# A decoder layer on eight cores: mixing-stage matmuls zero-padded to the full array, 16 warm-up matmuls, mixing rows normalised ahead of the wait for the own rows

## The chip, the cores and the metric

The kernel runs on the eight NeuronCores of one Trainium2 chip, two dies of four cores each. Every core computes one batch row of the layer, and no core waits for another inside the program. The metric is the device time of the slowest core in microseconds (us), as the median over several executions. A profile is one execution with the hardware profiler on. Its page shows the slowest core, and the trace holds all eight.

## What is computed

One layer in float32 over x of shape (8, 256, 128), in three residual parts. Only the first is touched by the change:

```python
xl = layernorm(x)
xx = xl + b_a * miu_x                       # b_a: the row before, less this row
h = tanh(xx @ A)                            # A is 128x160, so h is 2048x160
h = h.reshape(5, 2048, 32)                  # a plain reshape of memory, over all of the batch
miu = einsum('smk,skc->smc', h, Bp) + lam   # Bp is 5x32x128
x5 = xl + b_a * miu                         # five mixed inputs: w, k, v, r, g
w = td_miu + tanh(w_in @ tdA) @ tdB         # tdA 128x64, tdB 64x128
k = k_in @ Wk.T * exp(min(w, 0)); v = v_in @ Wv.T; r = r_in @ Wr.T
g = tanh(g_in @ Wg1) @ Wg2                  # Wg1 128x160, Wg2 160x128
y = wkv6(r, k, v, w, u)                     # a recurrence over 256 rows, by halves here
x = x + (groupnorm(y) * g) @ Wo.T
```

After it come cross-attention over 512 context rows (eight heads whose output is folded back by a reshape) and a mixture of 16 experts, four per row, with two shared ones.

## The kernel before

Each core holds 256 rows as two tiles of 128. Because of the plain reshape, the five slices of `h` that a core needs come from other rows than its own. So the host gives each core two sets of rows: `xmix`, the few rows from which it computes its slices of `h` (the "mixing rows", three tiles), and `xnat`, its own 256 rows. The engines run five instruction streams written out by hand, tied by semaphores, each in the order of its source lines.

SyncE (`sp`, L296 to L306) issues nearly all loads in one queue: `xmix`, `early` (identity, shift matrix, `A` and columns of constants), `xnat`, `bp`, `proj` (the weights of the first part), `ints`, `post`, `ctxT`, and six pieces of expert weights. GpSimd (POOL) loads `turn`, five register values that say where in `hT` each slice begins.

TensorE (PE) starts with `warm(10, 7)` at L908: ten bf16 matmuls of 512 columns on a zero tile. Then, in order: it reads `turn` (L914); transposes three mixing tiles and multiplies them by the shift matrix (L921, L923); computes `xx @ A` in three groups with `coefficients` (L930 for columns 0 to 127 of `A`, L931 for the last 32) with the transposes of the own rows (L936) between; and then runs the mixing stage. There `miu(p)` (L942) multiplies `bp` (32 partitions) by a slice of `hT`; L949 and L953 are the two halves of `w_in @ tdA` (64 columns), L958 is `tdB` (64 rows), L960 and L962 are r and k. After that `level(j)` (L978) runs the recurrence by halves in levels 0 to 7, each level waiting for DVE and POOL to decay `rp` and `kq`; L988, L991, L993, L998, L1005, L1008, L1012, L1013 and L1018 are matmuls set between levels.

VectorE (DVE) takes row statistics (`row_stats` L519, `mean_variance` L523, `with_eps` L528), waits for POOL's reciprocal root (`norm_rstd`, L325), and normalises (`normed`, L541). Before the change its order is: statistics of the mixing rows, wait for `d_x`, statistics of the own rows, and between those the normalisation of the mixing rows. Then `mix_input` (L572), the copy of own rows (L581), `dx` (L584), and per slot `mix_in` (L590) and the sum `x5` (L596); the column means of `Wv` (L601, L603); `kq` (L606), which starts the levels.

ScalarE (ACT) copies the transposed mixing rows (L385), computes the tanh of `h` in three groups of five instructions (`tanh_of`, L394, one for each 32-column part), the tanh of `w_in @ tdA` (L401), a centred copy of `wq` (L404, L406, L408), the decay `exp` (L410), `rp` (L415) and `kq0` (L417).

```python
def miu(p):
    t.matmul(MIU[p], bp[:, p, :], hT[:, p, bass.ds(turns[p], S)], start=True, stop=True).then_inc(miu_pe, 1)
```

Of the kernel before, what the change touches and what calls it, by code (L numbers as in the profile page):

```python
# [29 lines left out]
NS = 5  # L30
LR = 32
# [34 lines left out]
PROJ, NPROJ = _offsets((("tdA", TDR), ("tdB", C), ("WkT", C), ("WrT", C), ("WvT", C), ("Wg1", GR), ("Wg2a", C), ("Wg2b", C),  # L66
# [24 lines left out]
def decoder_layer(nc, xmix_d, early_d, turn_d, x_d, bp_d, proj_d, ints_d, post_d, ctxT_d, wffn_d, out_d):  # L91
# [4 lines left out]
    with ExitStack() as stack:  # L96
        def sb(name, shape, dt=F32):
            return stack.enter_context(nc.sbuf_tensor(name, shape, dt))

        def sem(name):  # L100
            return stack.enter_context(nc.semaphore(name))
# [11 lines left out]
        bp = sb("bp", [LR, NS, C])  # L113
# [18 lines left out]
        hT = sb("hT", [LR, NS, SRC * NS])  # L132
# [9 lines left out]
        w1 = sb("w1", [TDR, S])  # L142
        g1a = sb("g1a", [P, S])
        g1b = sb("g1b", [LR, S])
# [65 lines left out]
        init_p, mask_done = sem("init_p"), sem("mask_done")  # L210
# [66 lines left out]
        def head(n):  # L277
            return slice(n * HD, (n + 1) * HD)
# [15 lines left out]
        @block.sync  # L294
        def _(sp):
            sp.dma_start(xmix[:], xmix_d).then_inc(d_xmix, 16)  # L296
            sp.dma_start(early[:], early_d).then_inc(d_early, 16)
            sp.dma_start(xnat[:], x_v).then_inc(d_x, 16)
            sp.dma_start(bp[:], bp_d).then_inc(d_bp, 16)
            sp.dma_start(proj[:], proj_d).then_inc(d_proj, 16)  # L300
            sp.dma_start(ints[:], ints_d).then_inc(d_ints, 16)
            sp.dma_start(post[:], post_d).then_inc(d_post, 16)
            sp.dma_start(ctxT[:], ctxT_d).then_inc(d_ctx, 16)
            for k in range(EX // WCH):
                e = slice(k * WCH, (k + 1) * WCH)
                sp.dma_start(wffn[:, e], wffn_d[:, e]).then_inc(d_w[k], 16)  # L306

            sp.wait_ge(acc, ADDS)
            sp.dma_start(out_v, xtok[:]).then_inc(d_out, 16)
            sp.wait_ge(d_out, 16)  # L310

        @block.gpsimd
        def _(pool):
# [4 lines left out]
            g.memset(rp[:], 0.0).then_inc(init_p, 1)  # L318
            g.memset(at[:], 0.0).then_inc(init_p, 1)
# [59 lines left out]
        def _(act):  # L379
            a = nc.scalar  # L380
            act.preload_act_table(ACT.Exp)
            for k in range(MT):
                act.wait_ge(mix_pe, k + 1)
                n = len(SLOTS[k]) * ROWS
                a.activation(xmT[:, k, 0:n], bank[k][:, 0:n], ACT.Copy).then_inc(mixT_done, 1)  # L385

            def tanh_of(q):
                s0, s1 = PROJECTED[q]
                n = (s1 - s0) * SRC  # L390
                act.wait_ge(h_pe, q + 1)
                for i in range(NS):
                    src = bank[HB[q]][i * LR:(i + 1) * LR, 0:n] if i < P // LR else bank[HB[q]][0:LR, S:S + n]
                    last = a.activation(hT[:, s0:s1, :].rearrange("m s (t i) -> m (s t) i", i=NS)[:, :, i], src, ACT.Tanh)  # L394
                last.then_inc(h_done, 1)

            tanh_of(0)
            tanh_of(1)
            tanh_of(2)
            act.wait_ge(w1_pe, 1)  # L400
            a.activation(w1[:], bank[3][0:TDR, 0:S], ACT.Tanh).then_inc(w1_done, 1)  # L401

            act.wait_ge(d_post, 16)
# [29 lines left out]
            a.activation(g1b[:], bank[7][0:LR, S:2 * S], ACT.Tanh).then_inc(g1_done, 1)  # L433
# [81 lines left out]
        def _(dve):  # L515
            v = nc.vector

            def row_stats(i, src):
                v.bn_stats(stats[:, i, :], src).then_inc(ln_st, 1)  # L519

            def mean_variance(i):
                dve.wait_ge(ln_st, i + 1)
                v.bn_aggr(mv[:, i, :], stats[:, i, :]).then_inc(ln_mv, 1)  # L523

            def with_eps(first, tiles):

                dve.wait_ge(ln_mv, first + tiles)
                v.tensor_scalar(ve[:, first:first + tiles], mv[:, first:first + tiles, 1], 1e-5, None, ALU.add).then_inc(ln_ve, 1)  # L528
# [15 lines left out]
            v.memset(junk[:], 0.0).then_inc(junk_done, 1)  # L544
            own = lambda t: xnat[:, t, :]
# [37 lines left out]
            dve.wait_ge(init_p, 4)  # L583
# [318 lines left out]
        def _(pe):  # L902
# [8 lines left out]
            warm(10, 7)  # L911
# [13 lines left out]
            def coefficients(q):  # L925
                s0, s1 = PROJECTED[q]
                pe.wait_ge(xx_done, s1 // 2 + 1)
                n = (s1 - s0) * SRC
                b = bank[HB[q]]
                t.matmul(b[:, 0:n], A[:, 0:P], xx[:, s0 * SRC:s1 * SRC], start=True, stop=True)  # L930
                t.matmul(b[0:LR, S:S + n], A[:, P:GR], xx[:, s0 * SRC:s1 * SRC], start=True, stop=True).then_inc(h_pe, 1)  # L931
# [30 lines left out]
            t.matmul(bank[6][:, 0:S], W["WkT"], x5[:, K_], start=True, stop=True).then_inc(k_pe, 1)  # L962
            miu(V_)
# [29 lines left out]
            t.matmul(bank[7][0:LR, S:2 * S], W["Wg1"][:, P:GR], x5[:, G_], start=True, stop=True).then_inc(g1_pe, 1)  # L993
# [19 lines left out]
            t.matmul(bank[7][:, 0:S], W["Wg2b"][0:LR], g1b[:], start=False, stop=True).then_inc(g_pe, 1)  # L1013
# [158 lines left out]
def _lay_out(i):  # L1172
# [8 lines left out]
    for j in range(MASKED):  # L1181
        h = 1 << j
        for s in range(P):
# [12 lines left out]
            "WvT": g("L0_attn_Wv").T, "Wg1": g("L0_attn_Wg1"), "Wg2a": g("L0_attn_Wg2")[:P], "Wg2b": g("L0_attn_Wg2")[P:],  # L1196
# [46 lines left out]
```

## Time and profile before

| what | value |
|---|---|
| device time, median of 3 executions | 76.58 us (75.97 to 76.63) |
| span of the profiled execution, slowest core (core 7) | 74.4 us |
| spans of the eight cores | 69.4 to 74.4 us |
| PE busy | 66.8 us, 90% of the span |
| DVE, ACT, POOL busy | 47.5, 35.3, 27.6 us |

The profiled execution's time is known only as its span, from the first to the last instruction; the table's 76.58 us also holds what lies around it, so 76.58 less 74.4 leaves 2.2 us.
### The profile page before, as it was taken

How to read it: one execution, taken by the hardware profiler on the slowest of the kernel's cores; microseconds unless marked ns; L12 is line 12 of the kernel's file. 1: busy time of each engine (PE TensorE's matmuls, PEld its weight loads, DVE VectorE, ACT ScalarE, POOL GpSimd, SP SyncE). 2: the span in 40 equal slices, each digit the busy share in tenths (PEclk: the TensorE clock that was granted, in tenths of full speed). 3: DMA queues.
4: the chain of work that ended last, by engine and by line, in shares of the span. 5: the costliest groups of instructions: out<-in, count | busy, mean ns of one | idle time of the engine just before them, and what ended most of it. 6: DMA issues, size and time to landing. Idle time of an engine off the chain costs nothing.

```text
span 74.4 us, 1293 instructions; the slowest of 8 cores (69.4 to 74.4 us)
## 1 busy us (share of the span) xinstructions
PE 66.8 (90%) x384; PEld 50.6 (68%) x384; DVE 47.5 (64%) x178; ACT 35.3 (47%) x105; POOL 27.6 (37%) x56
## 2 busy tenths in 40 slices
PE   4951999999999999999999689869999999999960
PEld 2311866326556967959765289449999999999940
DVE  0056850243615996882997974845999999576970
ACT  6000368806242677165346778012964294856300
POOL 4650300000004765872699985581000003347000
PEclk9999555555555559999999999999999999999999
DMA  0997999999920000000000000000000000000002
GB/s 4 213 175 261 279 316 286 335 347 327 352 117 0 0 0 4 0 9 9 0 0 0 0 0 0 0 0 9 0 0 0 0 0 4 9 0 0 0 0 71
DMA packets 2231, 5.81 MB, mean 78 GB/s; under 512 B 272, under 2 KB 912, under 8 KB 2224
## 3 DMA queue, kind: packets, MB, share of 16 engines
q1 hardware_dynamic: 2192, 5.73, 25.5%
q8 instruction: 3, 0.05, 0.3%
q14 instruction: 4, 0.03, 0.2%
q0 software_dynamic: 32, 0.00, 0.0%
HBM read 5.60 MB, written 0.13 MB: 77 GB/s over the span
## 4 chain that ended last, share of the span: by engine, by line
PE 77%; DVE 9%; DMA 6%; POOL 2%; issue 1%; SPq 1%; DVEq 0%
PE ps L1144 11%; PE ps L978 8%; PE ps L942 7%; DMA xnat<-in_x 6%; PE ps L1134 5%; PE ps L1133 5%; PE ps L1132 5%; PE ps L1102 3%; PE ps L1084 3%; PE ps L930 2%; DVE nmax L693 2%; DVE xn L541 2%; PE ps L931 2%; PE ps L960 2%; PE ps L958 2%; POOL rstd L325 2%
## 5 line engine op out<-in xcount | busy, mean ns | idle before, releaser
L355 POOL TENSOR_TENSOR wl<-wffn,wh 128x256 fp32r<-128x256 f32 x15 | 10.5, 728 | 1.2 <-ACT wh L428 1.2
L1144 PE MATMUL ps<-wffn,aa 128*128 128x128 f32 x72 | 10.5, 276 | 0.0
L1132 PE MATMUL ps<-xfh,wh 128*128 128x256 f32 x30 | 9.6, 319 | 0.0
L1144 PEld LDWEIGHTS ps<-wffn,aa 128*128 128x128 f32 x72 | 9.3, 192 | 0.2 <-DVE aa L855 0.2
L504 ACT ACTIVATE sg<-ps 128x256 f32<-128x256 f32 x16 | 5.9, 384 | 7.1 <-PE ps L1134 7.0
L1134 PE MATMUL ps<-xfh,wl 128*128 128x256 f32 x30 | 8.5, 285 | 0.0
L1133 PE MATMUL ps<-xfl,wh 128*128 128x256 f32 x30 | 8.5, 282 | 0.0
L855 DVE TENSOR_TENSOR aa<-sg,ps 128x256 f32<-128x256 f32 (+1 forms) x17 | 6.7, 399 | 1.4 <-PE ps L1144 0.7
L341 POOL TENSOR_TENSOR tot<-tot 128x128 f32<-128x128 f32 (+5 forms) x6 | 1.8, 296 | 14.5 <-DVE kq L606 14.5
L908 PE MATMUL ps<-junk 128*128 128x512 bf16 x19 | 6.2, 478 | 0.9 <-DVE junk L544 0.9
L871 DVE SCALAR_TENSOR_TENSOR xtok<-ps,r_tw,xtok 128x128 f32<-128x128 f32 x20 | 6.0, 344 | 0.8 <-PE ps L1144 0.8
L978 PE MATMUL ps<-rp,kq 128*128 128x128 f32 (+1 forms) x28 | 6.4, 365 | 0.1
L978 PEld LDWEIGHTS ps<-rp,kq 128*128 128x128 f32 (+1 forms) x28 | 5.1, 238 | 1.9 <-DVE kq L606 0.7
L349 POOL TENSOR_TENSOR kq<-kq,tot 128x64 f32<-128x64 f32 x13 | 4.8, 378 | 3.4 <-PE ps L978 3.1
L590 DVE SCALAR_TENSOR_TENSOR mixed<-ps,early,dx 128x256 f32<-128x256 f32 x5 | 2.4, 481 | 5.3 <-PE ps L942 5.3
L1132 PEld LDWEIGHTS ps<-xfh,wh 128*128 128x128 f32 x30 | 5.8, 192 | 0.0
L942 PE MATMUL ps<-hT,bp 32*128 x10 | 5.7, 694 | 0.0
L1133 PEld LDWEIGHTS ps<-xfl,wh 128*128 128x128 f32 x30 | 5.7, 190 | 0.0
L1134 PEld LDWEIGHTS ps<-xfh,wl 128*128 128x128 f32 x30 | 5.6, 188 | 0.0
L325 POOL TENSOR_TENSOR rstd<-ve,neghalf 128x1 f32<-128x1 f32 (+1 forms) x6 | 3.8, 631 | 4.4 <-DVE ve L528 3.3
L631 DVE TENSOR_TENSOR rp<-rp,tot 128x128 f32<-128x128 f32 x13 | 4.0, 319 | 2.0 <-PE ps L978 1.5
L428 ACT ACTIVATE wh<-wffn 128x256 fp32r<-128x256 f32 x15 | 5.1, 407 | 0.0
(191 smaller groups left out, 134.1 us busy)
## 6 DMA issues: line engine op xcount, KB each, us to landing
wffn<-in_wffn SPq DMA_DIRECT2D x6, 576.0 KB, 11.7
proj<-in_proj SPq DMA_DIRECT2D x1, 497.0 KB, 6.6
post<-in_post SPq DMA_DIRECT2D x1, 416.0 KB, 7.5
early<-in_early SPq DMA_DIRECT2D x1, 279.0 KB, 4.6
ctxT<-in_ctxT SPq DMA_DIRECT2D x1, 256.0 KB, 7.9
xmix<-in_x_mix SPq DMA_DIRECT2D x1, 192.0 KB, 2.8
ints<-in_ints SPq DMA_DIRECT2D x1, 162.0 KB, 6.8
xnat<-in_x SPq DMA_DIRECT2D x1, 128.0 KB, 4.6
```

The lines of the kernel that those rows point to most:

```text
L325: g.tensor_tensor(rstd[:, t], ve[:, t], neghalf[:, t], ALU.pow).then_inc(ln_rstd, 1)
L355: g.tensor_tensor(wl[:, e - WHOLE], wffn[:, e, 0:2 * C], wh[:, e - WHOLE].bitcast(F32), ALU.subtract).then_inc(wl_done, 1)
L504: a.activation(sg[:, e % DEPTH, :], gate, ACT.Silu).then_inc(sg_done, 1)
L855: v.tensor_tensor(aa[:, e % DEPTH, t], sg[:, e % DEPTH, t], up[:, t], ALU.mult).then_inc(aa_done, 1)
L871: add(h, v.scalar_tensor_tensor(xtok[:, h, :], y_at(r, h), R["tw"][:, h, r:r + 1], xtok[:, h, :], ALU.mult, ALU.add))
L908: t.matmul(bank[b][:, 0:width], junk[:].to_broadcast([P, P]), junk[:].to_broadcast([P, width]), start=True, stop=True)
L942: t.matmul(MIU[p], bp[:, p, :], hT[:, p, bass.ds(turns[p], S)], start=True, stop=True).then_inc(miu_pe, 1)
L978: t.matmul(scores(j)[0:m, k * NH:(k + 1) * NH, :], kq[:, k * P:k * P + m], odd(both, h), start=True, stop=True).then_inc(lv[k], 1)
L1132: t.matmul(dst, hi, xfh[:], start=True, stop=False)
L1133: t.matmul(dst, hi, xfl[:], start=False, stop=False)
L1134: last = t.matmul(dst, lo, xfh[:], start=False, stop=True)
L1144: last = t.matmul(y_at(e, h), aa[:, e % DEPTH, tile(h)], wffn[:, e, 2 * C:3 * C], start=e <= E, stop=e != E)
```

## The change

What it does, part by part:

1. Full-array operands. `bp`, `hT`, `w1` and `g1b` grow from 32 or 64 partitions to 128, with zeros in the rest; `tdA` is padded with zero columns to 128, `tdB` to 128 rows and `Wg2b` with zero rows in front. L931 and L993 take the last 128 columns of `A` and `Wg1` in place of the last 32. The results that are used are the same.
2. `warm(16, 7)` in place of `warm(10, 7)`.
3. DVE normalises all three mixing tiles before it waits for the own rows.
4. POOL zeroes `bp` and `hT`, DVE takes over the zeroing of `rp` and `at`; the load of `bp` moves from SyncE's queue to ACT's and waits for POOL's zeroing.
5. A new order on PE (the two `tdA` matmuls together, `miu(G_)` behind k) and on ACT (the tanh of `w1` ahead of the third tanh group, the centred `wq` behind `kq0`).

```diff
-PROJ, ... ("tdA", TDR), ("tdB", C), ...
+PROJ, ... ("tdA", C), ("tdB", C), ...
-        bp = sb("bp", [LR, NS, C])
+        bp = sb("bp", [P, NS, C])
-        hT = sb("hT", [LR, NS, SRC * NS])
+        hT = sb("hT", [P, NS, SRC * NS])
...
-            sp.dma_start(bp[:], bp_d).then_inc(d_bp, 16)
...
-            g.memset(rp[:], 0.0).then_inc(init_p, 1)
-            g.memset(at[:], 0.0).then_inc(init_p, 1)
+            g.memset(bp[:], 0.0).then_inc(init_p, 1)
+            g.memset(hT[:], 0.0).then_inc(init_p, 1)
...
+            act.wait_ge(init_p, 3)
+            act.dma_start(bp[0:LR], bp_d).then_inc(d_bp, 16)
+            act.wait_ge(init_p, 4)
...
+            act.wait_ge(w1_pe, 1)
+            a.activation(w1[:], bank[3][:, 0:S], ACT.Tanh).then_inc(w1_done, 1)
             tanh_of(2)
...
+            normed(0, LN_MIX, 1, mix)
+            normed(1, LN_MIX + 1, MT - 1, lambda t: mix(1 + t))
             dve.wait_ge(d_x, 16)
-            for t in range(NK):
-                row_stats(LN_OWN + t, own(t))
-            normed(0, LN_MIX, 1, mix)
-            for t in range(NK):
-                mean_variance(LN_OWN + t)
-            with_eps(LN_OWN, NK)
-            normed(1, LN_MIX + 1, MT - 1, lambda t: mix(1 + t))
+            moments(LN_OWN, NK, own)
...
-            warm(10, 7)
+            warm(16, 7)
...
-                t.matmul(b[0:LR, S:S + n], A[:, P:GR], ...
+                t.matmul(b[:, S:S + n], A[:, GR - P:GR], ...
...
-            t.matmul(bank[3][0:TDR, 0:S], W["tdA"], xT[:, 1:], start=True, stop=False)
+            t.matmul(bank[3][:, 0:S], W["tdA"], xT[:, 1:], start=True, stop=False)
+            pe.wait_ge(mixed_done, W_ + 1)
+            t.matmul(bank[3][:, 0:S], W["tdA"], mixed[:, W_], start=False, stop=True).then_inc(w1_pe, 1)
             pe.wait_ge(h_done, 2)
             miu(R_)
...
             miu(K_)
-            pe.wait_ge(h_done, 3)
-            miu(G_)
             pe.wait_ge(w1_done, 1)
...
             t.matmul(bank[6][:, 0:S], W["WkT"], x5[:, K_], start=True, stop=True).then_inc(k_pe, 1)
+            pe.wait_ge(h_done, 3)
+            miu(G_)
             miu(V_)
...
-            t.matmul(bank[7][:, 0:S], W["Wg2b"][0:LR], g1b[:], start=False, stop=True).then_inc(g_pe, 1)
+            t.matmul(bank[7][:, 0:S], W["Wg2b"], g1b[:], start=False, stop=True).then_inc(g_pe, 1)
```

How the streams move. First PE, from the first `miu` to `miu(K_)` (64x256 and 128x256 are the output's partitions and columns):

```order
 L942 ISA
 L942 MATMUL ps<-hT,bp 128x256
-L949 MATMUL ps<-xT,proj 64x256
-L942 ISA
-L942 MATMUL ps<-hT,bp 128x256
-L953 MATMUL ps<-mixed,proj 64x256
+L949 MATMUL ps<-xT,proj 128x256
+L951 MATMUL ps<-mixed,proj 128x256
 L942 ISA
 L942 MATMUL ps<-hT,bp 128x256
```

The second `tdA` matmul, which used to stand behind `miu(R_)`, now stands directly behind the first.

Next PE, from `tdB` (`ps<-w,proj`) to the last of the `miu` matmuls:

```order
-L958 MATMUL ps<-w,proj 128x256
+L956 MATMUL ps<-w,proj 128x256
+L958 MATMUL ps<-x,proj 128x256
 L960 MATMUL ps<-x,proj 128x256
-L962 MATMUL ps<-x,proj 128x256
+L942 ISA
+L942 MATMUL ps<-hT,bp 128x256
```

`miu(G_)` moves from ahead of `tdB` to behind k, so two `miu` matmuls now stand between k and level 0.

ACT, from the tanh groups (`hT<-ps`) to the first copy of `post` weights, before and after:

```order
4 L394 ACTIVATE hT<-ps 32x52 x5
5 L394 ACTIVATE hT<-ps 32x104 x10
6 L401 ACTIVATE w<-ps 64x256
7 L404 ACTIVATE wqc,wq_mean<-post 128x128
8 L406 ACTIVATE wq_mean<-wq_mean 128x1
9 L408 ACTIVATE wqc<-post,wq_mean 128x128
10 L410 ACTIVATE tot<-ps,early 128x256
11 L415 ACTIVATE rp<-ps 64x2x128 x2
12 L417 ACTIVATE kq<-kq 128x256
```

and now:

```order
5 L397 ACTIVATE hT<-ps 32x52 x5
6 L397 ACTIVATE hT<-ps 32x104 x5
7 L403 ACTIVATE w<-ps 128x256
8 L397 ACTIVATE hT<-ps 32x104 x5
9 L406 ACTIVATE tot<-ps,early 128x256
10 L411 ACTIVATE rp<-ps 64x2x128 x2
11 L413 ACTIVATE kq<-kq 128x256
12 L415 ACTIVATE wqc,wq_mean<-post 128x128
13 L417 ACTIVATE wq_mean<-wq_mean 128x1
14 L419 ACTIVATE wqc<-post,wq_mean 128x128
```

The three `wq` instructions, which used to run ahead of the decay (`tot`), now run behind `kq0` (`kq<-kq`).

## Rows read from the trace of the kernel before

**Rows 1.** The page: the span, the clock granted and the DMA share in 40 slices.
```profile
span 74.4 us, 1293 instructions; the slowest of 8 cores (69.4 to 74.4 us)
...
PEclk9999555555555559999999999999999999999999
DMA  0997999999920000000000000000000000000002
```
**Rows 2.** The chain that ended last, core 7: start us, us, what.
```profile
12.45 1.15 PE ps L942 x2
...
19.98 1.15 PE ps L960 x2
21.14 0.85 PE ps L962 x2
...
23.14 1.15 PE ps L978 x4
...
29.35 0.76 PE ps L978 x4
...
30.56 0.64 PE ps L978 x4
...
32.86 0.62 PE ps L1013 x2
```
**Rows 3.** A window of core 7: us, busy of each engine, PEclk, DMA share, GB/s.
```profile
7.00:8.00 1.00, 0.83 (x5) 0.70 (x6) 0.85 (x7) 0.26 (x1) 0.56 (x1) 0.76 0.98 259
```
**Rows 4.** The same windows view, core 6.
```profile
12.00:13.00 1.00, 1.00 (x5) 0.58 (x4) 0.74 (x2) 0.99 (x5) 0.00 (x0) 1.00 0.96 322
13.00:14.00 1.00, 1.00 (x3) 0.53 (x3) 0.93 (x3) 0.68 (x3) 0.00 (x0) 0.61 1.01 313
```
**Rows 5.** Core 1: its warm-up, and line L936 (transposes of the own rows).
```profile
0.93 4.45 PE L908 MATMUL ps<-junk 128*128 128x512 bf16 x10 [0.93 <-DVE junk L544]
...
L936 PE MATMUL ps<-early,xn x2: 421/448/476, 8.9 to 9.2; 128*128 128x128 f32 x2
```
**Rows 6.** Line L936 on core 6.
```profile
L936 PE MATMUL ps<-early,xn x2: 273/301/329, 7.8 to 8.0; 128*128 128x128 f32 x2
```
**Rows 7.** Timeline of core 7: warm-up, first transpose, zeroing; then around `kq`.
```profile
0.94 3.88 PE L908 MATMUL ps<-junk 128*128 128x512 bf16 x10 [0.94 <-DVE junk L544]
...
2.04 0.55 POOL L318 MEMSET rp<- 128x512 f32 x1
...
7.15 0.30 PE L921 MATMUL ps<-early,xn 128*128 128x128 f32 x1 [2.33 <-DVE xn L541]
...
17.15 0.30 ACT L404 ACTIVATE wqc<-post 128x128 f32<-128x128 f32 x1
...
17.81 0.40 ACT L408 ACTIVATE wqc<-post,wq_mean 128x128 f32<-128x128 f32 x1
...
18.88 0.48 DVE L590 SCALAR_TENSOR_TENSOR mixed<-ps,early,dx 128x256 f32<-128x256 f32 x1
19.27 0.28 DVE L601 TENSOR_REDUCE wv_mean<-proj 128x2 f32<-128x128 f32 x1
...
22.10 0.42 DVE L606 SCALAR_TENSOR_TENSOR kq<-tot,ps 128x256 f32<-128x256 f32 x1 [2.35 <-PE ps L962]
```
**Rows 8.** Timeline of core 6: the first transpose, tanh groups and first `miu`.
```profile
5.77 0.45 PE L921 MATMUL ps<-early,xn 128*128 128x128 f32 x1 [0.39 <-DVE xn L541]
...
7.95 4.59 ACT L394 ACTIVATE hT<-ps 32x52 f32<-32x52 f32 x15 [0.53 <-PE ps L931]
...
9.52 0.69 PE L942 MATMUL ps<-hT,bp 32*128 x2
...
12.41 0.38 ACT L401 ACTIVATE w<-ps 64x256 f32<-64x256 f32 x1
```
**Rows 9.** DMA issues of core 7: KB, us from issue to landing.
```profile
bp<-in_bp SPq DMA_DIRECT2D x1, 80.0 KB, 4.4
turn<-in_turn POOLq DMA_DIRECT2D x1, 0.0 KB, 4.7
```

More of the change, by code:

```diff
@@ L65 @@
 EARLY, NEARLY = _offsets((("ident", P), ("shift", NS * SRC), ("A", NS * LR), ("cols", 10)))
-PROJ, NPROJ = _offsets((("tdA", TDR), ("tdB", C), ("WkT", C), ("WrT", C), ("WvT", C), ("Wg1", GR), ("Wg2a", C), ("Wg2b", C),
+PROJ, NPROJ = _offsets((("tdA", C), ("tdB", C), ("WkT", C), ("WrT", C), ("WvT", C), ("Wg1", GR), ("Wg2a", C), ("Wg2b", C),
                         ("hsel", NH)))
@@ L392, in tanh_of @@
                 for i in range(NS):
-                    src = bank[HB[q]][i * LR:(i + 1) * LR, 0:n] if i < P // LR else bank[HB[q]][0:LR, S:S + n]
-                    last = a.activation(hT[:, s0:s1, :].rearrange("m s (t i) -> m (s t) i", i=NS)[:, :, i], src, ACT.Tanh)
+                    src = bank[HB[q]][i * LR:(i + 1) * LR, 0:n] if i < P // LR else bank[HB[q]][P - LR:P, S:S + n]
+                    last = a.activation(hT[0:LR, s0:s1, :].rearrange("m s (t i) -> m (s t) i", i=NS)[:, :, i], src, ACT.Tanh)
                 last.then_inc(h_done, 1)
@@ L398, in _ @@
             tanh_of(1)
+            act.wait_ge(w1_pe, 1)
+            a.activation(w1[:], bank[3][:, 0:S], ACT.Tanh).then_inc(w1_done, 1)
             tanh_of(2)
-            act.wait_ge(w1_pe, 1)
-            a.activation(w1[:], bank[3][0:TDR, 0:S], ACT.Tanh).then_inc(w1_done, 1)
+            act.wait_ge(w2_pe, 1)
+            a.activation(dec[:], bank[3][:, S:2 * S], ACT.Exp, bias=col["td_miu"]).then_inc(dec_done, 1)
+            act.wait_ge(r_pe, 1)
+            act.wait_ge(init_v, 2)
+            for n in range(NH):
+                a.activation(rp[head(n), :, n, :], bank[4][head(n), 0:S].rearrange("p (k t) -> p k t", k=NK), ACT.Copy).then_inc(r_done, 1)
+            act.wait_ge(k_done, 1)
+            a.activation(kq0[:], kq[:], ACT.Copy).then_inc(kq0_done, 1)
             act.wait_ge(d_post, 16)
@@ L948, in _ @@
             pe.wait_ge(d_proj, 16)
-            t.matmul(bank[3][0:TDR, 0:S], W["tdA"], xT[:, 1:], start=True, stop=False)
+            t.matmul(bank[3][:, 0:S], W["tdA"], xT[:, 1:], start=True, stop=False)
+            pe.wait_ge(mixed_done, W_ + 1)
+            t.matmul(bank[3][:, 0:S], W["tdA"], mixed[:, W_], start=False, stop=True).then_inc(w1_pe, 1)
             pe.wait_ge(h_done, 2)
             miu(R_)
-            pe.wait_ge(mixed_done, W_ + 1)
-            t.matmul(bank[3][0:TDR, 0:S], W["tdA"], mixed[:, W_], start=False, stop=True).then_inc(w1_pe, 1)
             miu(K_)
-            pe.wait_ge(h_done, 3)
-            miu(G_)
             pe.wait_ge(w1_done, 1)
-            t.matmul(bank[3][:, S:2 * S], W["tdB"][0:TDR], w1[:], start=True, stop=True).then_inc(w2_pe, 1)
+            t.matmul(bank[3][:, S:2 * S], W["tdB"], w1[:], start=True, stop=True).then_inc(w2_pe, 1)
             pe.wait_ge(x5_dve, 1)
@@ L992, in _ @@
             level(2)
-            t.matmul(bank[7][0:LR, S:2 * S], W["Wg1"][:, P:GR], x5[:, G_], start=True, stop=True).then_inc(g1_pe, 1)
+            t.matmul(bank[7][:, S:2 * S], W["Wg1"][:, GR - P:GR], x5[:, G_], start=True, stop=True).then_inc(g1_pe, 1)
             level(3)
```

24 lines of the change are left out of this document (9 added, 15 removed).

## The prediction

> **What bounds the kernel now.** I read the page first, then the chain of waits, then the clock in windows for all cores, and last the timeline of the start. The page of core 7 shows a span of 74.4 us and a granted clock at the low level from slice 5 to slice 15, roughly 7.5 to 28 us [rows 1]. The chain of waits names PE in one unbroken run over that stretch: from the first mixing matmul at 12.45 to level 0 at 23.14 and level 4 at 29.35 nothing else appears in it [rows 2]. So the end is set there by how long PE takes, and PE takes twice its time because of its clock.
>
> When does the clock move? On core 7 it falls in the window 7.00:8.00 (0.76 on average), after PE sat idle for 2.33 us behind a warm-up of 3.88 us [rows 3, 7], and the page has it low up to about 28 us [rows 1]. During 12.45 to 23 PE was never idle, and yet the clock stayed down; what ran there were matmuls with 32 or 64 rows or 64 columns. It came back once full-array matmuls alone had run for some microseconds. Core 6 tells the same from the other side: its rows came early, PE waited only 0.39 us after the warm-up [rows 8], its clock stayed at 1.00 through the transposes and fell only in 13.00:14.00 (0.61) [rows 4], after the 32-row and 64-column matmuls that began at 9.52. Core 6 is the fastest by far, 69.4 us, the low end of the page's spans [rows 1]. Core 1 has no early record of its clock, but its transposes at 8.9 us took 448 ns [rows 5] where core 6 took 301 ns at full clock [rows 6]. On core 1 ten warm-up matmuls never raised the clock at all. So all eight cores run the mixing stage, or most of it, at 1.2 GHz.
>
> **The change, part by part.** I write s for the start of the first transpose (L921); it is 7.15 on core 7 [rows 7].
>
> Warm-up and earlier mixing rows. Today s is set by the own rows: DVE stands in `wait d_x` before it normalises mixing rows. With that wait gone, the mixing tiles are ready before 6 us (core 6, whose own rows held nothing up, began at 5.77 [rows 8]), and s is set by the later of two others. One is `turn`: issued at 1.24, landed after 4.7 us [rows 9], and then about 0.9 us of register work; this gives 6.9 on core 7 and less elsewhere. The other is the warm-up: ten matmuls at the low clock take 4.45 us on core 1 [rows 5], so 16 take 7.1, from 0.93 to 8.0 at most. Once the clock rises the rest take half. On core 7 it rose before the ten were through, for they took 3.88 [rows 7]; on core 6 it had risen when L936 ran at 7.8 [rows 6]; a core like core 1 would, I estimate, get it by about 7. That ends the warm-up between 6 and 7.5 us. The time is that of the slowest core, so I take s = 7.4 (bounds 6.9 and 8.0), 0.25 us later than now. This part alone costs; what it buys is the clock.
>
> Zero padding, at either clock. Behind a matmul of other array shape, the weight load is not overlapped: L960, behind the 64-row `tdB`, takes 1.15 us, and L962, the same matmul behind a full one, takes 0.85 [rows 2]. The chain has seven such steps of 0.30 us and two 64-column ones of 0.2, together 2.5 us at the low clock. After level 6 the same holds at full clock for L1013 (0.62 us with 32 rows [rows 2]) and L1018 behind it: about 0.2 us each, 0.4 in sum, on the chain.
>
> s to `kq`, at the full clock. Core 6 needs 3.75 us from s to its first `miu` and 2.18 to its first tanh [rows 8]; some 0.4 of each was before its clock rose, so 3.4 and 1.8. From there two chains run. ACT: 15 tanh take 4.59 us, the tanh of w 0.38 [rows 8], about 0.25 of waiting for `w1_pe`, the decay 0.47: it ends at s + 7.6. PE and DVE: first `miu` and two `tdA` with one DVE step of 0.48 [rows 7] between, to s + 5.0; `miu(R_)` and `miu(K_)` need the second tanh group (s + 4.8) and end at s + 5.9; `tdB` to 6.4; DVE then needs 2 x 0.9 for R and K, so r ends at 6.95 and k at 7.85. Now the new order bites: DVE's stream has `mix_in(G_)` and the `Wv` means ahead of `kq`, and `miu(G_)` now stands behind k on PE. So 0.45 for `miu(G_)`, 0.48 for `mixed`, 0.28 and some 0.2 for the means [rows 7], then `kq` 0.42: `kq` ends near s + 9.8, level 0 starts at s + 9.9. Before it was 23.14 - 7.15 = s + 16.0. Bounds: s + 9.0 if the PE/DVE part overlaps better, s + 11 if every step slips.
>
> Levels 0 to 4. Now 29.35 - 23.14 = 6.2 us [rows 2]; levels 4 and 5, at full clock, start 1.21 us apart [rows 2], so at the least 4 x 1.2 = 4.8. Against that, the centred `wq` (17.15 to 18.21, 1.06 us on ACT [rows 7]) now runs behind `kq0`, and L988, which waits for it, stands ahead of level 1: PE waits there till 1.4 us behind `kq`, some 0.3 us more than now. I take 5.3. Level 4 starts at s + 15.2.
>
> What hides the rest at no cost: DVE's two zeroings run at the very start, where DVE waits for `xmix`. POOL's (128x512 took 0.55 us at 2.04 [rows 7]; `bp` has 640 columns, 0.7, and `hT` 1300, 1.4) end at about 4.2, where POOL waits for the first variance; without that cover they cost up to 0.3, and s hides that too. `bp` is issued from ACT at about 2.8 in place of 2.1; 4.4 us to landing [rows 9] makes 7.6, and s + 3.4 is 10.8. SyncE's later issues move 0.5 us earlier. DVE's `mix_input(0)` now stands behind the own statistics; today all of these are done about when L921 starts, 7.15 [rows 7], and `mix_input(0)` isn't due before s + 0.75.
>
> Sum. Level 4 at 7.4 + 15.2 = 22.6, where it is 29.35 now. From there to the end 74.4 - 29.35 = 45.0, less 0.4 = 44.6. Span 67.2; plus the 2.2 us around the span, 69.4. A stretch of little PE work remains (from `miu(V_)` to level 1, with only level 0 in 2.5 us); if the clock falls behind it for a few microseconds, PE pays about 0.9 in the levels, but then on cores whose warm-up ended early, and half of that again is covered by their earlier start. I put 0.2 on the sum for it: **69.6 us**.
>
> **Rivals.**
>
> A. The clock falls again in the first stage. For it: after the warm-up come transposes and short matmuls with waits on ACT and DVE, as on core 7 before its fall. Against it: core 6 kept 1.00 through the same stage with 0.39 us of idle time [rows 4, 8], and the new mixing stage is denser. Price: from s to level 0 at the low clock, with padding, 16.0 - 2.5 = 13.5 in place of 9.9; with a return part way about 2.9 us: 72.5 us. The Trainium skill bears on this ("TensorE: Matmul & The Clock Gate", Part 4: PE-mode transpose): it says that a PE transpose does not count as busy time for the clock in the way a matmul does. By that rule a stage that opens with transposes would lose the clock, as in this rival; core 6's rows speak against its deciding here.
>
> B. The clock isn't helped at all before 25 us: the padding doesn't count as work for it, and only the overlap of weight loads is gained. For it: 100% busy PE didn't raise it before. Against it: it rose on every core after a few microseconds of full-array matmuls. 76.58 - 2.5 - 0.4 + 0.25 = 73.9 us.
>
> C. Slower: `bp` comes late. Its load now sits in a queue of its own, behind POOL's zeroing. If it were served behind all that SyncE has queued, it would land when the transfers end, in slice 12, near 22.3 us [rows 1], and `miu(W_)` with it. From there to level 4 it is 11.8 us, so level 4 at 34.1, 4.75 later than now: 76.58 + 4.75 - 0.4 = 80.9 us. It decides from a landing at about 17.9. Against it: both small loads landed within 5 us of issue with SyncE's queue full [rows 9].
>
> D. As forecast, but ACT and DVE overlap better (level 0 at s + 9.0, levels 4.8): 68.2 us.
>
> **How the numbers follow.** Forecast 0.62, D 0.10, A 0.15, B 0.08, C 0.03, and 0.02 for a gain that some unseen wait eats up. The forecast's own range is 68.4 to 71.4. To hold 8 in 10 the range must reach D below and A above: 67.6 to 73.0. A measurement of this kernel tells about 1% from no change. Faster by over 1% is the forecast, D, A and B: 0.95. Within 1%: 0.02. Slower: C, 0.03.
>
> **What would show it.** In the changed profile: L908 x16 ending at 6 to 7.5 us with the next PE instruction right behind it; every core's clock rising before 7.5 and 1.00 over the mixing stage; L942 taking 0.43 to 0.45 from start to start; level 0 near 17.3 and level 4 near 22.6 on the slowest core; `kq` waiting on DVE's own order behind `miu(G_)`; L988 waiting on ACT. Wrong would be: windows at 0.50 between 8 and 20 us (A or B), `miu` waiting on the load of `bp` (C), or a chain through the mixing stage that ACT's tanh groups fill instead of what I listed.

## The result, and the profile after

The changed kernel takes 69.52 us (median of four executions, 68.92 to 69.74), beside 76.6 us for the kernel before on the same chip: a ratio of 0.909, with a 95% interval of 0.9025 to 0.9157. The profiled execution took 69.74 us, its spans by core are 66.7 to 68.0 us. Some executions of any of these kernels come out longer with a die at a lower clock; medians here are over all executions, while ratios and their intervals leave those out. The forecast was 69.6. It came out close partly because several of its terms were off in both directions, which the section on the prediction takes apart.

The page of core 7, the slowest, against [rows 1]:

```profile
span 68.0 us, 1308 instructions; the slowest of 8 cores (66.7 to 68.0 us)
...
PEclk9999999999965899999999999999999999999999
```

The low clock that filled slices 5 to 15 is gone but for slices 12 to 14, where it is low for 3.4 us (19.05 to 22.46). The windows of core 7 show where (stretch, length, PE busy and its instructions, granted clock, DMA share, GB/s); they answer to [rows 3]:

```profile
7.00:8.00 1.00, 0.80 (x9) 1.00 0.93 266
12.00:13.00 1.00, 1.00 (x6) 1.00 0.97 297
17.00:18.00 1.00, 0.72 (x4) 1.00 1.02 364
18.00:19.00 1.00, 0.49 (x4) 1.00 0.97 359
19.00:20.00 1.00, 1.00 (x6) 0.52 1.04 346
...
22.00:23.00 1.00, 1.00 (x9) 0.77 0.04 13
```

From the warm-up on, through transposes, short matmuls and the whole mixing stage, the clock is 1.00. It falls only at 19.0, behind two windows in which PE was busy 0.72 and 0.49 of the time, and comes back at 22.5. Cores 0, 3 and 4 show the same fall, at 18.5 to 19.3; cores 1, 2, 5 and 6 show none.

The chain of waits of core 7 (start, length, what), against [rows 2]:

```profile
10.41 0.60 PE ps L942 x2
...
15.36 0.45 PE ps L942 x2
15.83 0.48 DVE mixed L590
...
18.51 0.49 PE ps L988 x2
19.00 0.70 PE ps L978 x4
...
23.27 0.77 PE ps L978 x4
...
27.22 0.47 PE ps L1018 x2
```

PE's unbroken run from 12.45 to 23.14 has become short pieces of PE (0.45 us for one `miu`, which is two matmul instructions, where it was 1.15) with DVE between. Level 4 starts at 23.27 where it started at 29.35: 6.1 us of the 6.4 that the span lost.

Last the timeline of core 7 (start, busy, instruction, and in brackets how long the engine had been idle and what ended it), against [rows 7, 8]:

```profile
0.93 5.82 PE L908 MATMUL ps<-junk 128*128 128x512 bf16 x16 [0.93 <-DVE junk L546]
...
6.60 0.27 PE L921 MATMUL ps<-early,xn 128*128 128x128 f32 x1
...
7.65 0.70 POOL L324 TENSOR_TENSOR rstd<-ve,neghalf 128x2 f32<-128x2 f32 x1 [1.53 <-DVE ve L530]
...
9.04 0.44 PE L936 MATMUL ps<-early,xn 128*128 128x128 f32 x2 [0.54 <-DVE xn L543]
...
10.29 0.69 PE L942 MATMUL ps<-hT,bp 128*128 x2
...
14.66 0.70 PE L960 MATMUL ps<-x,proj 128*128 128x256 f32 x2 [0.16 <-DVE x L596]
...
15.83 0.48 DVE L590 SCALAR_TENSOR_TENSOR mixed<-ps,early,dx 128x256 f32<-128x256 f32 x1 [1.22 <-PE ps L942]
...
16.62 0.42 DVE L606 SCALAR_TENSOR_TENSOR kq<-tot,ps 128x256 f32<-128x256 f32 x1
...
17.10 0.72 PE L978 MATMUL ps<-rp,kq 128*128 128x128 f32 x4 [0.88 <-DVE kq L606]
...
18.51 0.49 PE L988 MATMUL ps<-wqc,post 128*128 128x128 f32 x2 [0.69 <-ACT wqc L419]
```

Read from the top: the warm-up ends at 6.7, and the first transpose (s) starts at 6.60, since an operation of the pipeline may begin before the last one's modelled end. The own rows come late (POOL's root at 7.65, L936 waits for DVE). The first `miu` is at 10.29 and k at 14.66. Then 2.44 us pass to level 0 (17.10), in which PE is idle for 0.88 and DVE works through `mixed(G)` and the `Wv` means before `kq`. L988 waits 0.69 us for ACT's centring of `wq`.

### The profile page after: what moved, and what is told of

It is laid out like the page before. It is cut to its first block, busy times and chain, and to the rows that moved or that the text cites. A ratio compares the mean times of both kernels' runs of the same rounds, so it can differ in the third digit from the quotient of the medians.

```text
span 68.0 us, 1308 instructions; the slowest of 8 cores (66.7 to 68.0 us)
## 1 busy us (share of the span) xinstructions
PE 59.9 (88%) x390; PEld 48.6 (72%) x390; DVE 48.4 (71%) x180; ACT 34.7 (51%) x105; POOL 28.3 (42%) x56
## 4 chain that ended last, share of the span: by engine, by line
PE 65%; DVE 17%; DMA 5%; POOL 5%; issue 2%; ACT 2%; DVEq 0%; POOLq 0%
PE ps L1144 12%; PE ps L978 6%; PE ps L1134 5%; PE ps L1133 5%; PE ps L1132 5%; DMA xmix<-in_x_mix 5%; POOL rstd L324 5%; PE ps L1102 3%; DVE xn L543 3%; PE ps L1084 3%; DVE mixed L590 3%; PE ps L942 2%; DVE nmax L693 2%; PE ps L984 2%; DVE stats L521 2%
## 5 line engine op out<-in xcount | busy, mean ns | idle before, releaser
L908 PE MATMUL ps<-junk 128*128 128x512 bf16 x25 | 8.1, 485 | 0.9 <-DVE junk L546 0.9
L978 PE MATMUL ps<-rp,kq 128*128 128x128 f32 (+1 forms) x28 | 5.6, 332 | 0.9 <-DVE kq L606 0.9
L908 PEld LDWEIGHTS ps<-junk 128*128 128x128 bf16 x25 | 2.9, 122 | 4.8 <-issue 2.9
L375 POOL TENSOR_TENSOR side<-ys 128x256 f32<-128x256 f32 x1 | 0.7, 731 | 11.2 <-ACT ys L513 11.2
```

Source lines behind the costliest of these rows:

```text
L908: t.matmul(bank[b][:, 0:width], junk[:].to_broadcast([P, P]), junk[:].to_broadcast([P, width]), start=True, stop=True)
L978: t.matmul(scores(j)[0:m, k * NH:(k + 1) * NH, :], kq[:, k * P:k * P + m], odd(both, h), start=True, stop=True).then_inc(lv[k], 1)
```

## The experiments

All medians are over four executions (six for the padding-only kernel). Kernels ran on several chips, so across groups I compare ratios to the kernel before, which each group ran beside its own; the changed kernel's is 0.909. The table gives PE's starts in us on one core, from the timelines; each of these cores is at full clock from k on (the padding-only one was at the low clock at its first `miu`). Lines of the kernels with an edit ahead of PE's stream are shifted by one or two.

| kernel, core | first transpose | first miu | k | level 0 | level 4 |
|---|---|---|---|---|---|
| changed, core 1 | 7.04 | 10.39 | 14.75 | 17.19 | 22.32 |
| padding only, core 7 | 7.39 | 12.10 | 16.33 | 17.52 | 22.56 |
| `wq` ahead, core 7 | 7.02 | 11.00 | 15.28 | 17.73 | 22.78 |
| kq first, core 7 | 6.82 | 10.38 | 14.75 | 16.04 | 21.53 |
| both, core 1 | 6.38 | 9.93 | 14.22 | 15.51 | 20.84 |
| old late order, core 7 | 6.44 | 10.25 | 14.86 | 16.04 | 21.11 |

### 1. Ten warm-up matmuls in the changed kernel

```diff
-            warm(16, 7)
+            warm(10, 7)
```

> The changed kernel with ten warm-up matmuls in place of 16. Theory (the long warm-up is what gives every core the full clock in the mixing stage): some cores start the stage at the low clock, as three did before, others lose it in the gap behind a short warm-up; their windows between 8 and 14 us show 0.50 or transposes (L936) of 0.45 us, and padding brings the clock back only within the mixing stage. Time 71.0 to 73.5 us. Rival (padding alone does it, and the six extra matmuls only hold PE up): the first transpose starts 0.5 us or more earlier and the time is 68.5 to 69.5 us.

Measured: 72.62 us (72.06 to 73.37), against 76.47 for before. Seven of the eight cores lost the clock between 7.6 and 9.5 us, that is in the first stage. Core 0 in windows:

```profile
8.00:9.00 1.00, 0.00 (x0) 1.00 0.93 284
9.00:10.00 1.00, 0.79 (x4) 0.76 0.95 330
...
15.00:16.00 1.00, 1.00 (x4) 0.50 0.94 295
16.00:17.00 1.00, 1.00 (x5) 0.82 1.01 323
```

PE did nothing in 8:9, and the clock fell behind that; it came back in 16:17. Idle time does not tell the cores apart, though: between warm-up and fall the seven had been idle for 1.0 to 2.4 us in all, and core 1, which kept the clock, for 1.5 up to the transposes of its own rows at 8.7. All seven came back between 11.8 and 16.4 us, in the padded mixing stage, where the cores of the kernel before needed until 23.5 to 28.5. The theory holds: the six added matmuls are worth about 3 us (ratio of the medians 0.950, against 0.909). The same kernel shows what padding does at the low clock (core 4, the first `miu` and the two `tdA` matmuls), beside the first half of `tdA` in the chain of the kernel before (core 7):

```profile
11.86 1.10 PE L942 MATMUL ps<-hT,bp 128*128 x2
12.75 1.06 PE L949 MATMUL ps<-xT,proj 128*128 128x256 f32 x2
13.60 1.22 PE L951 MATMUL ps<-mixed,proj 128*128 128x256 f32 x2
```

```profile
13.60 1.05 PE ps L949 x2
```

The steps from start to start are 0.89 us for the `miu`, where [rows 2] has 1.15, and 0.85 for the `tdA` matmul, where it was 1.05. That is 0.26 and 0.20 us for a change of shape, near the 0.30 and 0.2 of the prediction. The weight loads show where it comes from: L949's first load starts here at 12.33, 0.42 us ahead of its matmul, while L960's in the kernel before starts with its matmul, at 19.91.

### 2. Everything but the padding

```diff
-                t.matmul(b[:, S:S + n], A[:, GR - P:GR], ...
+                t.matmul(b[0:LR, S:S + n], A[:, P:GR], ...
-            t.matmul(bank[3][:, S:2 * S], W["tdB"], w1[:], ...
+            t.matmul(bank[3][:, S:2 * S], W["tdB"][0:TDR], w1[0:TDR], ...
...
```
(and the same for L942, both `tdA`, L993, L1013 and the tanh operations between them)

> The changed kernel with the matmuls back at 32 and 64 rows and 32 and 64 columns; warm-up, orders and zeroings stay. Theory (matmuls on part of the array do not hold the clock up): all cores enter the stage at full clock and lose it between 10 and 15 us, back at 22 to 26 us, as core 6 did before; 72.0 to 74.0 us. Rival (the warm-up and the closer work are enough, padding only overlaps weight loads): the clock stays at 1.00 until 18 us on all cores and the time is 69.9 to 70.8 us.

Measured: 75.47 us, ratio 0.984 (0.973 to 0.995). Worse than either side expected, and the cores fall into two kinds. Four of them (0, 3, 6, 7) kept 1.00 up to 18.4 to 19.8 us, and their spans are 68.5 to 69.8. The other four lost it at 10.6 to 11.3 and got it back at 24.6 to 28.2; in each of the four executions the slowest core is of this kind (mean clock 0.883 to 0.886). Core 5 in windows, then two rows of its timeline, last a window of core 0:

```profile
9.00:10.00 1.00, 0.48 (x4) 1.00 1.06 318
10.00:11.00 1.00, 1.00 (x6) 0.79 1.02 322
11.00:12.00 1.00, 1.00 (x4) 0.50 0.97 293
...
20.00:21.00 1.00, 1.00 (x3) 0.50 0.91 323
...
27.00:28.00 1.00, 1.00 (x4) 0.68 0.02 8
28.00:29.00 1.00, 0.93 (x9) 1.00 0.00 0
```

```profile
16.57 1.22 PE L956 MATMUL ps<-w,proj 64*128 64x256 f32 x2
17.72 1.22 PE L958 MATMUL ps<-x,proj 128*128 128x256 f32 x2
```

```profile
13.00:14.00 1.00, 1.00 (x5) 1.00 0.92 313
```

From 10 to 21 us PE is busy in every window of core 5, as in the kernel before, and the steps are 1.15 us again. So 16 warm-up matmuls carry the clock to the mixing stage, and without padding half of the cores lose it around its start. The time is the slowest core's, so nearly the whole gain goes with them. It is worse than expected since the new late order costs more at the low clock: from k to level 0 these four cores take 3.5 us, where the kernel before took 2.14.

The split of the cores narrows what the padding does. The other four ran the whole unpadded mixing stage at 1.00, so matmuls on part of the array do not by themselves take the clock. On core 5 it fell 1.0 us before the first `miu` (11.53), behind two windows with PE busy 0.63 and 0.48; two of the padded kernels of sections 5 and 7 show a fall at 10.4 to 10.9 on one core too. What differs is the return: 3.4 us later in those, 13.7 to 17.1 us later here.

At full clock the padding is worth little. Core 0 kept the clock over the mixing stage here and in the changed kernel, and lost it in both for 3.4 us in the levels. From its first `miu` to k it took 4.51 us, with padding 4.28 (14.36 less 10.08); from its first `miu` to the end 58.5 and 57.5. So some 1.0 us of the 5.7 between the two kernels (0.984 against 0.909) is there without the clock, and the rest of what padding gives is the clock.

### 3. The padding alone

The changed kernel with ten warm-up matmuls, the own rows' statistics first on DVE, and PE's and ACT's late order of before. The zeroings and the load of `bp` on ACT's queue stay.

> The kernel before with the padding alone (ten warm-up matmuls, the old orders on DVE, ACT and PE; the zeroings and the load of bp as in the changed kernel). Theory (padded matmuls count as work for the clock): it comes back inside the mixing stage, before 20 us on every core, and the time is 71.5 to 73.5 us. Rival (padding only overlaps weight loads): the clock comes back at 24 to 26 us and the time is 73.5 to 74.5 us.

Measured: 70.44 us, ratio 0.923 (0.915 to 0.930): better than both expectations. On six cores the clock fell at 7.2 to 9.0, as it did before the change, but it came back at 12.0 to 15.8. Core 3:

```profile
8.00:9.00 1.00, 1.00 (x8) 0.85 0.93 294
9.00:10.00 1.00, 1.00 (x7) 0.50 1.00 325
...
15.00:16.00 1.00, 1.00 (x5) 0.74 1.08 350
16.00:17.00 1.00, 1.00 (x6) 1.00 0.97 286
```

Padding does not only save the switches, it brings the clock back inside the mixing stage. In all six executions the mean clock of a core is 0.949 or more, where cores of the kernel before have 0.861 to 0.884 in every one of its seven. Rival B of the prediction falls with this run. What in the padding does it, the used rows and columns of the array or the weight loads that now overlap, no run separates. The run also showed something that the prediction had not: from k to level 0 it is 1.19 us here and 2.44 in the changed kernel, and L988 starts 0.56 us behind level 0, not 1.41. The new late orders cost time.

### 4. DVE's old order of own rows, with all else changed

```diff
+            dve.wait_ge(d_x, 16)
+            for t in range(NK):
+                row_stats(LN_OWN + t, own(t))
             normed(0, LN_MIX, 1, mix)
```

> The changed kernel with DVE's old order: the mixing rows wait for the own rows again. Theory (the start is set by the warm-up and the turn load on most cores, and by the own rows only where they land late): the first transpose is 0 to 1.0 us later, the clock holds over the mixing stage, 69.4 to 70.3 us. Rival (the idle gap behind the warm-up brings the fall of the clock back): 71.5 us or more, with windows at 0.50 before 14 us.

Measured: 70.39 us (69.63 to 73.67), ratio 0.919 (0.905 to 0.932). On six cores the first transpose came at 7.38 to 8.29, behind a warm-up that had ended 0.5 to 1.6 us before; the clock held nevertheless up to 18 us or longer. So an idle gap of up to 1.6 us behind 16 warm-up matmuls did not cost the clock. The interval overlaps with the changed kernel's, so all that can be said is that the move is worth some 0.7 us by the ratios, not clear of noise, and is not what holds the clock.

### 5. The late order: ACT's, DVE's, both, and the old one

Four kernels that ran beside the same chip's kernel before (76.24 us). First all of the old late order in the changed kernel (padding, 16 warm-up matmuls and the mixing rows first stay):

```diff
+            miu(G_)
             pe.wait_ge(w1_done, 1)
             t.matmul(bank[3][:, S:2 * S], W["tdB"], w1[:], ...
...
-            pe.wait_ge(h_done, 3)
-            miu(G_)
             miu(V_)
```
(with the two `tdA` matmuls apart again, and on ACT `tanh_of(2)` and the three steps of `wq` ahead of the decay)

> The changed kernel (warm-up of 16, own rows late on DVE, padding) with ACT's and PE's late order of before: tanh_of(2) and the centring of wq ahead of the decay, miu(G_) ahead of the matmul of k. Theory (the new late orders cost time, because kq stands behind mixed(G_) on DVE, and that behind miu(G_), which now comes after k): from the matmul of k to level 0 it is 1.2 us as in the padding-only kernel, not 2.4; level 0 at about 15.9 on core 7 (17.1 in the changed kernel), level 0 to level 4 5.0 us, level 4 near 21.0 to 21.5; median 67.5 us (66.8 to 68.4). Rival (the late orders are neutral or good, and the padding-only kernel was close for another reason): 69.2 to 69.9, or more.

Measured: 67.94 us (67.53 to 68.69), ratio 0.890 (0.883 to 0.896); its interval doesn't touch the changed kernel's. Core 7:

```profile
14.86 0.59 PE L962 MATMUL ps<-x,proj 128*128 128x256 f32 x2
...
15.29 0.60 PE L942 MATMUL ps<-hT,bp 128*128 x2
15.57 0.42 DVE L606 SCALAR_TENSOR_TENSOR kq<-tot,ps 128x256 f32<-128x256 f32 x1 [0.40 <-PE ps L962]
...
16.04 0.72 PE L978 MATMUL ps<-rp,kq 128*128 128x128 f32 x4 [0.16 <-DVE kq L606]
...
16.60 0.38 PE L988 MATMUL ps<-wqc,post 128*128 128x128 f32 x2
```

L962 is k. PE has only one `miu` behind it, DVE takes `kq` at once, level 0 follows k by 1.18 us and L988 level 0 by 0.56. On one core (6) the clock was low from 10.9 to 14.3; on the others it was 1.00 throughout, and no core showed the fall at 18 to 19.

Then parts. `kq` ahead of `mix_in(G_)` on DVE, `miu(V_)` behind level 0 on PE:

```diff
-            mix_in(G_)
...
             v.scalar_tensor_tensor(kq[:], dec[:], 1.0, bank[6][:, 0:S], ALU.min, ALU.mult).then_inc(k_done, 1)
+            mix_in(G_)
```

> The changed kernel with DVE's mix_in(G_) moved behind kq, and PE's miu(V_) moved behind level 0; ACT untouched. Theory (DVE's order holds kq back by some 1.2 us): level 0 at about 15.9 to 16.2 on core 7, L988 still waits for ACT's centring of wq, which follows kq0, and moves with it; level 4 some 1.0 to 1.3 us earlier; median 68.4 us (67.8 to 69.0). Rival (something else, such as the keys' copy or the levels, takes up the gain): level 0 earlier, level 4 not, median 69.2 to 69.8.

Measured: 68.43 us, ratio 0.897 (0.890 to 0.904). Level 0 is 1.29 us behind k; level 4 then takes 5.49 us from level 0 and not 5.13, so part of the gain is given back. ACT's centring of `wq` ahead of its wait for `kq`, alone:

> The changed kernel with ACT's three steps that centre wq ahead of its wait for kq, and nothing else. Theory (most of L988's wait of 0.7 us is given back, since level 2 waits for DVE and POOL: in the cores at full clock level 0 to level 4 takes 5.13 us with the wait and 5.04 in the padding-only kernel without it): 0.1 to 0.3 us, median 69.0 to 69.5 us. Rival (the wait counts in full): level 1 and all behind it 0.5 to 0.7 us earlier, median 68.7 to 69.0.

Measured: 69.13 us, ratio 0.908 (0.901 to 0.915), no difference that these runs can tell. The rows of core 7 say why:

```profile
17.73 0.72 PE L978 MATMUL ps<-rp,kq 128*128 128x128 f32 x4 [0.88 <-DVE kq L606]
...
18.29 0.38 PE L988 MATMUL ps<-wqc,post 128*128 128x128 f32 x2
...
18.97 0.82 PE L978 MATMUL ps<-rp,kq 128*128 128x128 f32 x4 [0.30 <-POOL kq L348]
```

L988's wait is gone (0.56 us behind level 0), but level 1 now waits 0.30 us for POOL, and level 4 comes 5.05 us behind level 0 where the changed kernel's undisturbed cores have 5.13. A wait of 0.69 us was worth 0.1 at level 4. Both together:

> As the kernel with kq first on DVE, and ACT's three steps that centre wq ahead of its wait for kq. Theory: level 0 at 15.9 to 16.2, L988 without a wait and 0.55 us behind level 0, level 1 1.25 us behind level 0 and not 1.73; with less idle time on PE the clock keeps 1.00 on most cores; median 67.6 us (66.8 to 68.4). Rival (the levels wait for DVE and POOL anyway, and the clock falls behind the thin stretch all the same): 68.4 or more.

Measured: 68.13 us, ratio 0.893 (0.888 to 0.898). The time fits the theory; the detail does not: L988 came 0.99 us behind level 0, not 0.55, since `miu(V_)` stands between the two now.

By the ratios 1.5 us lie between the changed kernel and the old late order (0.019 of 76.4), and 0.9 of it comes with `kq` no longer behind `mixed(G)` (the kq-first kernel). The table shows the same by its starts: from the first `miu` to level 4 it is 11.93 us in the changed kernel, 11.15 with kq first, 10.91 with both and 10.86 in the old order.

### 6. Does a thin stretch take the clock at 19 us?

```diff
             level(0)
+            warm(3, 6)
             pe.wait_ge(wq_step, 3)
```

> The changed kernel with three junk matmuls (bf16, 512 columns, 0.21 us each at the full clock) between level 0 and L988, where PE waits 0.69 us. Theory (the clock fell on four of eight cores at 18 to 19 us because PE had little to do between miu(V_) and level 1): no core falls below 1.00 between 17 and 23, level 0 to level 4 takes 5.1 to 5.3 us on every core and not 5.9 to 6.2 on some; the median gains less than that, 69.0 to 69.4 us, since the cores with the fall were the earlier ones. Rival (the fall has another cause): some cores at 0.50 there again, median 69.4 to 69.8.

Measured: 69.37 us, ratio 0.904 (0.894 to 0.913). Core 3 in windows:

```profile
18.00:19.00 1.00, 1.00 (x7) 1.00 1.03 383
19.00:20.00 1.00, 0.97 (x7) 1.00 0.96 359
```

The fall did not appear on any core in the four executions (32 mean clocks of 0.996 or more), where the changed kernel's four had eight cores at 0.971 to 0.975. Level 0 to level 4 takes 5.13 or 5.14 us on all cores. So filling the wait kept the clock, and it was worth 0.4 us by the ratios, with intervals that overlap, which can't be told from nothing. The kernel with `wq` ahead, which has more real work in that place, showed no fall either.

### 7. Further: own rows last, 13 warm-up matmuls, an early load

On the old late order, first the own rows behind all mixing groups, on DVE and PE:

```diff
             mix_input(0)
-            normed(2, LN_OWN, NK, own)
             mix_input(1)
             mix_input(2)
+            normed(2, LN_OWN, NK, own)
```

> The kernel with the late order of before, and besides the own rows behind all three groups of mixing rows: on DVE mix_input(1) and (2) ahead of normalising them, on PE coefficients(1) and (2) ahead of their transposes. Theory: in the kernel without this, three cores with late own rows had L931's second group at 10.6 instead of 9.8 and the first miu at 10.8 to 10.9 instead of 10.3; now ACT's tanh groups follow each other with no gap on every core, the first miu comes 3.4 us behind the first transpose everywhere, and the slowest core gains 0.3 to 0.5 us: median 67.6 us (67.2 to 67.9). Rival (own rows then hold back the difference dx and mixed(W)): no gain, 67.9 to 68.3.

Measured: 68.39 us, ratio 0.889 (0.883 to 0.896), against 0.890 without: no gain. Core 7, the slowest, shows what is next:

```profile
7.62 0.49 DVE L521 BATCH_NORM_STATS2 stats<-xnat 128x6 f32<-128x128 f32 x2 [1.14 <-DMA xnat<-in_x]
...
8.80 0.42 PE L930 MATMUL ps<-xx,early 128*128 128x52 f32 x2 [1.73 <-DVE xx L572]
```

DVE had waited 1.14 us for the load of `xnat` ahead of the own rows' statistics, and `mix_input(0)` stands behind them; so PE waited 1.73 us for `xx`. By this trace it is the statistics, not the normalisation, that would have to move; no run tried it. Core 7 then lost the clock from 10.4 to 13.8.

Thirteen warm-up matmuls:

> The kernel with the late order of before, and 13 warm-up matmuls in place of 16. Theory (the warm-up's length is what holds the clock up through the first stage; with 10 it fell on seven of eight cores at 8 to 9 us): PE idle ahead of the first transpose on some cores, the clock falls at 8 to 11 on one to four of them, for 3 to 7 us; those cores reach level 4 1 to 2 us late; median 68.3 to 69.5 us. Rival (13 are enough): the first transpose 0.3 to 0.5 us earlier, all cores at 1.00, median 67.4 to 67.8.

Measured: 69.29 us, which settles nothing: 67.95 and 68.14 us in two executions, in which every core's mean clock was 0.994 or more, and 70.44 and 71.44 in two in which one or two cores were at 0.950 to 0.975. No ratio came of it. In the profiled one the first transpose was at 5.7 to 6.8 and no core lost the clock. Two executions are somewhat above the rival's times and two above the theory's; what happened in the latter no trace shows.

The load of `bp` issued first on ACT, with only partitions 32 to 127 zeroed, by DVE; on top of own rows last:

> As the kernel with the own rows behind the mixing groups, and the load of bp issued ahead of ACT's table load (only the 96 rows below it are zeroed, now by DVE in its idle time, so that it waits for nothing). Theory (the load took 6.6 to 7.9 us from its issue at 2.73 and came in on one or two cores just when the first miu needed it, 10.6 on core 6): it lands before 7.5 everywhere, and the slowest core gains another 0.1 to 0.3 us; median 67.4 us (67.0 to 67.8). Rival (its landing hangs on the transfers ahead of it and not on its issue; nothing waits for it, or it delays the mixing rows): no gain or up to 0.4 us later than the kernel without it.

Measured: 68.27 us (68.26 to 68.30), ratio 0.889 (0.884 to 0.895). The load, in the changed kernel and here (core 7: size, median us from issue to landing):

```profile
bp<-in_bp ACTq DMA_DIRECT2D x1, 80.0 KB, 7.4
```

```profile
bp<-in_bp ACTq DMA_DIRECT2D x1, 80.0 KB, 3.1
```

Issued at 0.74 it landed at 3.9, issued at 2.73 it landed at 10.1; and the time is the same. Nothing is gained by it at the median; its four executions lie within 0.04 us, where those of the kernel without it spread over 0.55.

## Why the prediction was right, and where its terms were wrong

The sum for the profiled execution was 7.4 + 9.9 + 5.3 + 44.6 + 2.2, and 0.2 for the clock, 69.6 in all. Core 7 has 6.60 + 10.50 + 6.17 + 44.73 + 1.74 = 69.74. The mechanism was right; the sizes were these:

**The start s: 7.4 forecast, 6.60 measured**, outside of the bounds of 6.9 to 8.0 on this core. The warm-up of 16 took 5.82 us there and 5.2 to 6.4 on the others: the clock rose at 4.9 to 6.6 us on the seven cores whose trace records it, earlier than the 7 that I had estimated. The mixing rows were not late: all eight cores had s between 5.99 and 7.21.

**s to level 0: 9.9 forecast, 10.50 measured** (10.1 to 10.9 over the cores). The path was as described: `miu(G_)` behind k, `mixed(G)` and the means ahead of `kq`; the two chain rows at 15.36 and 15.83 are that. The first `miu` came at s + 3.7, not 3.4, on core 7, because the own rows waited for POOL's root (L936, 0.54 us); the rest is in steps of 0.1. What I did not ask is what the order could have been instead: I priced 1.4 us of `miu(G_)`, `mixed(G)` and means ahead of `kq` into the sum without marking it as the change's largest loss. The old late order shows it, 1.5 us of the time.

**Levels 0 to 4: 5.3 forecast, 6.17 measured on core 7, 5.13 on the cores that kept the clock.** This is the fall that I had priced at 0.9 us and weighed down to 0.2. The price was nearly right (1.04), and so was the place; the weight was wrong for the profiled core, where it counted in full. The filler kernel shows that the thin stretch brings it on. Over executions it counts for about 0.4 by the ratios, not clear of noise, since most cores don't show it. The wait of L988 was there (0.69 us) but worth 0.1 by the kernel with `wq` ahead, not the 0.3 that I took.

**From level 4 on: 44.6 forecast, 44.73 measured.** L1013 and L1018 took 0.43 and 0.47 us in the chain, from 0.62 and 0.63.

**Around the span: 2.2 forecast, 1.74 measured.** In every recorded execution the time less the longest span is 1.73 to 1.84 us. My term was the median less one execution's span, so it held half a microsecond of the spread between executions.

**`bp`: landing forecast 7.6, measured 10.13** on core 7, because the load took 7.4 us from ACT's queue and not the 4.4 that SyncE's had in [rows 9]. The cover I had named, from 7.6 to 10.8, was nearly used up: the first `miu` ran at 10.29. Rival C had its direction right and its size far off (it wanted 22).

**The rivals.** A, the clock falling in the first stage, did not happen with 16 matmuls and did with ten, on seven of eight cores. Transposes followed the warm-up on both; ahead of the fall PE had been idle for 1.0 to 2.4 us in all, but so had cores that kept the clock (core 1 with ten matmuls, 1.5 us; core 7 with 16 and DVE's old order, 1.6). The Trainium skill says ("TensorE: Matmul & The Clock Gate", Part 4: PE-mode transpose) that transposes do not count as busy time for the clock in the way matmuls do. By that the changed kernel's first stage was at risk; its windows at 7:8 and 12:13 have 1.00, so the transposes did not decide it here. The prediction put core 6's fall at 13 us down to the 32-row and 64-column matmuls ahead of it; the unpadded kernel has four cores that kept the clock over the whole mixing stage with them, so what the runs show is that these matmuls don't bring a lost clock back. B fell with the padding-only kernel. D, a better overlap (68.2 us), is close to what other orders reached, but not the order of this change.

Alone, the parts give: padding 6.0 us (0.923), the warm-up of 16 about 3 on top of it (72.62 to 69.5), mixing rows first some 0.7, not clear of noise, and the late orders take back 1.5. They don't add up, since the warm-up without padding leaves half of the cores at the low clock in the mixing stage, and padding with ten matmuls gets it back by 16 us. Ten warm-up matmuls gave 72.62 us in the new order and 70.44 in the old, 2.2 us apart. The traces place this on the slowest core of each (core 0, level 4 at 25.84 and 23.75): 1.25 us between k and level 0, 0.45 between the first `miu` and k, 0.1 in the levels, and 0.3 in a first `miu` that is no earlier with the mixing rows first (12.54 against 12.24). There DVE took the own rows' statistics ahead of `mix_input(0)` and waited 1.56 us for the load of `xnat`, and PE 2.1 us for `xx`: the wait for the own rows had moved, and not gone. Two cores of the former (2 and 7) also lost the clock a second time, at 21 to 22 us.

## What to carry to other kernels

If a stage is bound by PE at the low clock though PE is never idle, look at the shapes: full-array operands, with zeros, can bring the clock back, and the matmuls stream no more columns for it; a warm-up has to be long enough (16 matmuls held the clock over idle gaps of up to 1.6 us, ten lost it with 1.0 us of idle time on core 6), and to help on every core it needs work behind it that can bring a lost clock back. When a change gives a long stretch back, read every order behind it again at the new speed: `mixed(G)`, set behind k's `miu` matmuls and ahead of `kq`, held level 0 back by 1.25 us (2.44 against 1.19 behind k, of which 0.25 comes back in an earlier k). A wait that the trace names, such as 0.69 us here, is worth only what its successor does not wait for anyway.

## What the hardware showed that was not expected

One program shows the clock differently from core to core in the same execution: without padding four cores kept 1.00 to 18 us and four lost it at 10 to 11, with first transposes between 6.0 and 7.0 us on all eight. The four that lost it are those whose clock had risen first, at 3.7 to 4.4 us in the trace's clock records, against 4.8 to 6.2 on the others; what sets that is not shown. An 80 KB load took 7.4 us on core 7 (6.5 to 7.4 over the cores) when it was issued at 2.73 beside SyncE's loads, 4.4 in SyncE's own queue at 2.1, and 3.1 (2.7 to 3.9) when issued at 0.74, ahead of them; the page has the DMA engines busy at 0.9 or more in slices 2 to 12 but one. And a PE that was never idle from 11 to 21 us stayed at 0.50 with 32-row, 64-row and 64-column matmuls among its work (core 5 without padding), while with padding the same work brought the clock back 3.4 to 6.8 us after it fell (six cores of the padding-only kernel).
